# The scan of a Mamba block: GpSimd weighs the states of two neighbouring units in one operation instead of one

## The chip, the core and the metric

The program runs on one core of a Trainium2 chip. The metric is the device time of one execution in microseconds (us). Five engines take part, each with its own list of instructions: PE (TensorE, matrix products), DVE (VectorE), ACT (ScalarE), POOL (GpSimd) and SP, which here only issues transfers. They wait for each other through semaphores.

## The reference, cut to what matters

The program computes a tokenizer, a Mamba block, a small mixture of experts, an attention layer and a second mixture of experts, for 64 sequences of 248 steps. Only the recurrence of the Mamba block is touched:

```python
def step(h, inp):
    dt_t, B_t, C_t, u_t = inp
    dA = jnp.exp(dt_t[..., None] * A)
    h = dA * h + (dt_t * u_t)[..., None] * B_t[:, None, :]
    y = jnp.einsum('bds,bs->bd', h, C_t)
    return (h, y)
```

There are 256 channels and 16 states for each. For each state, `h` is a running sum along time. The output `y` is the sum over the 16 states of `h` times `C`.

## The kernel before, in words

The function `scan` runs 32 jobs. A job is a pair of sequences, 496 columns (2 times 248 steps). A job is cut into 16 units, called places, p = 0 to 15. A place holds two of the 16 states (one in each half of the 128 partitions) for one half of the channels, and it has two quarters, j = 0 and 1, of 64 channels each. One place is thus a tile of 128 partitions by 2 by 496 elements.

What is done for a place:

- ACT computes the decay factors by an exponential (`feed`, line 1081), one operation for each quarter, after the scan of the same quarter two places back.
- The drive, dt times u times B, comes from one of three engines. For odd places PE makes it (`make_drive`, line 1031); for places 6 and 14 POOL makes it (line 1235, tile `pdrive`); for the other six even places DVE makes it (line 1175, tile `drive`), just ahead of the scan of the place before.
- DVE scans each quarter (`run`, line 1197) and writes `state[p % 4]`. There are four tiles of states, so the scan of place p waits until the states of place p - 4 have been weighed (the semaphore `parted`).
- POOL weighs the states with C (`weigh`, line 1245): `part[p % 4]` is `state[p % 4]` times the second row of `bc[o]`, where `o` is `couple(p)`. It waits for both scans of the place (`scanned`) and until PE has summed `part` of four places back (`summed`).
- PE adds `part` to the output in PSUM (`add_up`, line 986).

Beside this POOL computes dt times u for the next job (line 1225, tile `dtu`) after place 4, and makes the drive of place p + 4 ahead of weighing place p, for p = 2 and 10. DVE multiplies the finished output of the job before by its gate (`gate`, line 1204, tile `gated`) after the scan of place 2; for that it waits until PE has added all 16 places of that job.

The order on each engine is written out in the loops `pair` of the engines' blocks; `all_jobs` repeats them. Nothing reorders it. SP reloads `bc` for the next job when `parted` has reached the last place that reads it (`refill`).

Two neighbouring places p and p + 1, p even, have the same half of the channels and the neighbouring tiles `bc[o]` and `bc[o + 1]`.

Of the kernel before, what the change touches and what calls it, by code (L numbers as in the profile page):

```python
# [5 lines left out]
ALU = mybir.AluOpType  # L6
# [117 lines left out]
def over_tiles(row, tiles):  # L124

    rows, width = row.shape
    return row.unsqueeze(1).broadcast_to([rows, tiles, width])
# [60 lines left out]
def number(t, s):  # L188
    return t * SLOTS + s
# [595 lines left out]
def scan(nc, io, spill, rates, mixed, ident):  # L785
# [22 lines left out]
    def couple(p):  # L808

        return (p // 4) * 2 + p % 2  # L810

    def half_of(p):

        return p % 4 // 2

    with Scope(nc, "scan") as sc:
# [7 lines left out]
                                                                                              "dtu"))  # L824
        twice_dt, twice_dtu = ([sc.sb(f"{n}{s}", [P, KH, 2, PAIR]) for s in slots] for n in ("twice_dt", "twice_dtu"))

        bc = [sc.sb(f"bc{o}", [P, 2, PAIR]) for o in range(len(ORDER))]
        drive = [sc.sb(f"drive{r}", [P, 2, PAIR]) for r in range(2)]
        pdrive = [sc.sb(f"pdrive{r}", [P, 2, PAIR]) for r in range(NPOOL)]
        state = [sc.sb(f"state{r}", [P, 2, PAIR]) for r in range(DEPTH)]  # L830
        part = [sc.sb(f"part{r}", [P, 2, PAIR]) for r in range(DEPTH)]
        gated = sc.sb("gated", [P, KH, PAIR])
        out_sb = [sc.sb(f"out_sb{s}", [P, ROWS * D]) for s in slots]
        decay_ps = [sc.bank(f"decay_ps{j}") for j in quarters]
# [22 lines left out]
        def counted(t, s, p):  # L857

            return number(t, s) * PLACES + p

        def scans(count, j):

            return (count + 2) * 2 + j + 1

        with nc.Block() as block:
            @block.sync
            def _(sp):
# [39 lines left out]
                def load_rates(t, s, o):  # L907

                    for i in range(2):
                        n = 2 * ORDER[o] + i  # L910
                        if o % 2:
                            sp.dma_start(bc[o][lanes[i], 1, :],
                                         rates[bass.ds(number(t, s), 1), n, 1, :].broadcast_to([D, PAIR])
                                         ).then_inc(bc_in[o], 16)
                        else:
                            sp.dma_start(bc[o][lanes[i], :, :].rearrange("p x c -> p (x c)"),
                                         rates[bass.ds(number(t, s), 1), n:n + 1].rearrange("a n x c -> (a n) (x c)")
                                         .broadcast_to([D, 2 * PAIR])).then_inc(bc_in[o], 16)

# [57 lines left out]
            def _(pe):  # L977
# [3 lines left out]
                def add_up(t, s, p):  # L981

                    pe.wait_ge(parted, counted(t, s, p) + 1)
                    pe.sem_inc(seen, 1)
                    for j in quarters:
                        last = pe.matmul(y_ps[lanes[j], half_of(p), 0:PAIR], fold[:, :], part[p % DEPTH][:, j, :],  # L986
                                         start=False, stop=(p in (PLACES - 3, PLACES - 1)), skip_group_check=True)
                    last.then_inc(summed, 1)

# [70 lines left out]
            def _(act):  # L1060
# [5 lines left out]
                def keep_b(t, s, m):  # L1066

                    act.wait_ge(bc_in[2 * m], (number(t, s) + 1) * 32)
                    before = sum(p < 4 * m for p in DVE_DRIVES)
                    if m or not is_job(t, s, 0):  # L1070
                        act.wait_ge(driven, number(t, s) * NDVE + before)
                    act.activation(b_ps[:, 0:PAIR], bc[2 * m][:, 0, :], ACT.Copy).then_inc(b_kept, 1)

                def feed(t, s, p):

# [77 lines left out]
            def _(dve):  # L1153
# [24 lines left out]
                def run(t, s, p):  # L1178
                    count = counted(t, s, p)
                    if p in POOL_DRIVES:  # L1180
                        at = POOL_DRIVES.index(p)
                        dve.wait_ge(pool_driven, number(t, s) * NPOOL + at + 1)
                        source = pdrive[at]
                    elif p in PE_DRIVES:
                        source = drive_ps
                    else:
                        dve.wait_ge(driven, number(t, s) * NDVE + DVE_DRIVES.index(p) + 1)
                        source = drive[p // 2 % 2]
                    if p >= DEPTH or not is_job(t, s, 0):

                        dve.wait_ge(parted, count - DEPTH + 1)
                    for j in quarters:
                        dve.wait_ge(decay_ready, count * 2 + j + 1)
                        if p in PE_DRIVES:
                            dve.wait_ge(pe_driven, (number(t, s) * NPE + PE_DRIVES.index(p)) * 2 + j + 1)
                        factor = decay_sb[j] if p in PE_DRIVES else decay_ps[j]
                        dve.tensor_tensor_scan(state[p % DEPTH][:, j, :], factor[:, 0:PAIR], source[:, j, 0:PAIR], 0.0,  # L1197
                                               ALU.mult, ALU.add).then_inc(scanned, 1)

                def gate(t, s):  # L1200
# [19 lines left out]
            @block.gpsimd  # L1220
            def _(pool):

                def step_times_input(t, s):
                    pool.wait_ge(ins_in[s], t * 32 + 32)
                    pool.tensor_tensor(dtu[s][:, :, :], steps[s][:, :, :], inner[s][:, :, :],
                                       ALU.mult).then_inc(dtu_ready, 1)

                def make_drive(t, s, p):

                    at, o = POOL_DRIVES.index(p), couple(p)  # L1230
                    pool.wait_ge(twice_dtu_in[s], t * 64 + 64)
                    pool.wait_ge(bc_in[o], (number(t, s) + 1) * 32)
                    if not is_job(t, s, 0):
                        pool.wait_ge(scanned, scans(counted(t, s, p) - PLACES, 1))
                    pool.tensor_tensor(pdrive[at][:, :, :], twice_dtu[s][:, half_of(p), :, :], over_tiles(bc[o][:, 0, :], 2),  # L1235
                                       ALU.mult).then_inc(pool_driven, 1)

                def weigh(t, s, p):
                    count, o = counted(t, s, p), couple(p)
                    pool.wait_ge(bc_in[o], (number(t, s) + 1) * 32)  # L1240
                    pool.wait_ge(scanned, scans(count, 1))
                    if p >= DEPTH or not is_job(t, s, 0):

                        pool.wait_ge(summed, count - DEPTH + 1)
                    pool.tensor_tensor(part[p % DEPTH][:, :, :], state[p % DEPTH][:, :, :],  # L1245
                                       over_tiles(bc[o][:, 1, :], 2), ALU.mult).then_inc(parted, 1)

                def pair(t, s):
                    for p in range(PLACES):
                        if p + LEAD in POOL_DRIVES:  # L1250
                            make_drive(t, s, p + LEAD)
                        weigh(t, s, p)
                        if p == EARLY + 1 and not is_job(t, s, PAIRS - 1):
                            step_times_input(*job_after(t, s))
                step_times_input(0, 0)
                all_jobs(pool, PAIRS, pair)
# [1507 lines left out]
```

## Time and profile before

| | us |
|---|---|
| Time, median of 3 runs (lowest, highest) | 3546.38 (3542.87, 3549.61) |
| The profiled execution's own time | 3546.25 |
| Its span in the profile | 3543.7 |
| PE busy, whole span | 2968.0 (84%) |
| DVE busy | 2504.9 (71%) |
| ACT busy | 2079.9 (59%) |
| POOL busy | 2053.7 (58%) |
| DVE scans (line 1197), 1024 operations | 1149.9 (575.2 + 430.4 + 144.3) |
| POOL weighs (line 1245), 512 operations | 1156.5 |

The shares are means over the whole span. The scan stage is the part from about 549 us (the first scan) to about 1922 us (the last gate), and the engines' load in it is another than in the span as a whole. In a timeline row, a merged group of operations counts from the first start to the last end; DVE and POOL start an operation a little before the one before it has ended, so the distance from start to start is shorter than the duration of one.

### The profile page before, as it was taken

The page shows a single profiled execution, that of the slowest core. Times are in us where ns is not written, and L with a number is a line of the kernel's source. Part 1 is how long each engine was busy: PE and PEld are TensorE (multiplying, and loading weights), DVE is VectorE, ACT ScalarE, POOL GpSimd, SP SyncE. Part 2 cuts the span into 40 slices and gives each one's busy share as a digit, 9 for nine tenths or more (in the row PEclk, how much of TensorE's full clock was granted, in tenths as well). Part 3 has the DMA queues.
Part 4 walks back from the last instruction along what each step waited for, and adds up shares of the span by engine and source line. Part 5 has one row for each costly group of instructions (what it writes and reads, how often), then busy time and mean ns, then how long its engine had stood idle before and what let it go on. Part 6 is the DMA issues. An engine that isn't in the chain of part 4 may idle for free. (4 is left out here: it accounts for less than half of the span.)

```text
span 3543.7 us, 87507 instructions
## 1 busy us (share of the span) xinstructions
PE 2968.0 (84%) x26826; PEld 1908.4 (54%) x26826; DVE 2504.9 (71%) x3668; ACT 2079.9 (59%) x4428; POOL 2053.7 (58%) x1279
## 2 busy tenths in 40 slices
PE   8968956778787777878775976999798985999999
PEld 4546644445444444544443764666576863555555
DVE  2447758999999999999996874444453355555665
ACT  2237867788788887888884753444343453343443
POOL 2228877999999999999997531222110121222222
PEclk9979978999999999999998967999898976999999
DMA  2225548666666666666662420101101123333332
GB/s 87 76 82 207 212 176 182 162 154 153 160 153 153 160 153 156 164 160 163 160 159 64 129 72 20 25 25 26 29 24 31 44 62 70 75 74 74 74 74 51
DMA packets 353388, 378.86 MB, mean 107 GB/s; under 512 B 192907, under 2 KB 310029, under 8 KB 349197
## 3 DMA queue, kind: packets, MB, share of 16 engines
q1 hardware_dynamic: 353292, 377.67, 41.7%
q8 instruction: 51, 0.84, 0.1%
q14 instruction: 45, 0.36, 0.0%
HBM read 261.21 MB, written 79.74 MB: 96 GB/s over the span
## 5 line engine op out<-in xcount | busy, mean ns | idle before, releaser
L1245 POOL TENSOR_TENSOR scan.part<-scan.state,scan.bc 128x992 f32<-128x992 f32 x512 | 1156.5, 2289 | 20.1 <-DVE scan.state L1197 19.5
L1031 PE MATMUL scan.drive_ps<-scan.diag,scan.dtuT 124*64 124x124 f32 x8192 | 541.3, 277 | 162.3 <-DVE scan.state L1197 143.7
L1031 PEld LDWEIGHTS scan.drive_ps<-scan.diag,scan.dtuT 124*64 124x64 f32 x8192 | 461.5, 139 | 344.8 <-issue 344.4
L986 PE MATMUL scan.y_ps<-scan.part,scan.fold 128*64 128x496 f32 x2048 | 517.7, 594 | 115.7 <-POOL scan.part L1245 115.3
L1197 DVE TENSOR_TENSOR_SCAN scan.state<-scan.decay_sb,scan.drive_ps 128x496 f32<-128x496 f32 x512 | 575.2, 1163 | 0.3 <-issue 0.3
L1081 ACT ACTIVATE scan.decay_sb<-scan.twice_dt,scan.a_neg 128x494 f32<-128x494 f32 x512 | 353.9, 704 | 168.7 <-DVE scan.state L1197 168.5
L1197 DVE TENSOR_TENSOR_SCAN scan.state<-scan.decay_ps,scan.drive 128x496 f32<-128x496 f32 x384 | 430.4, 1160 | 0.3 <-ACT scan.decay_ps L1081 0.3
L2688 POOL TENSOR_TENSOR moe2.accT<-moe2.accT,moe2.wy 128x256 f32<-128x256 f32 x217 | 157.5, 726 | 441.4 <-DVE moe2.wy L2655 441.4
L2612 ACT ACTIVATE moe2.hid<-moe2.hid_ps,moe2.b 128x256 f32<-128x256 f32 x496 | 208.3, 471 | 340.6 <-PE moe2.hid_ps L2561 340.6
L1081 ACT ACTIVATE scan.decay_ps<-scan.twice_dt,scan.a_neg 128x494 f32<-128x494 f32 x512 | 336.2, 665 | 58.8 <-DVE scan.state L1197 58.5
L1098 ACT ACTIVATE scan.diag<-keep.ident,scan.bT 124x124 f32<-124x124 f32 x1024 | 343.8, 384 | 36.8 <-DMA scan.bT<-rates 36.2
L2644 DVE TENSOR_SCALAR moe2.hid<-moe2.hid_ps,moe2.b 128x256 f32<-128x256 f32 x496 | 217.1, 479 | 190.3 <-PE moe2.hid_ps L2561 190.3
L986 PEld LDWEIGHTS scan.y_ps<-scan.part,scan.fold 128*64 128x64 f32 x2048 | 140.1, 137 | 297.8 <-issue 297.4
L2561 PE MATMUL moe2.hid_ps<-moe2.now,moe2.w 64*128 64x256 f32 x1984 | 283.9, 405 | 6.2 <-ACT moe2.now L2625 6.2
L2572 PE MATMUL moe2.y_ps<-moe2.hid,moe2.w 128*64 128x256 f32 x1984 | 270.7, 394 | 6.6 <-DVE moe2.hid L2644 6.6
L1175 DVE TENSOR_TENSOR scan.drive<-scan.b_ps,scan.twice_dtu 128x992 f32<-128x992 f32 x192 | 223.8, 1166 | 19.7 <-DMA scan.twice_dtu<-scan.dtu 19.7
L2561 PEld LDWEIGHTS moe2.hid_ps<-moe2.now,moe2.w 64*128 64x128 f32 x1984 | 172.7, 188 | 105.3 <-issue 90.3
L1994 ACT ACTIVATE moe1.a_sb<-moe1.a_ps,moe1.b 128x256 f32<-128x256 f32 x248 | 104.1, 471 | 152.3 <-PE moe1.a_ps L1934 152.3
L2572 PEld LDWEIGHTS moe2.y_ps<-moe2.hid,moe2.w 128*64 128x64 f32 x1984 | 121.0, 136 | 125.8 <-issue 89.8
L1197 DVE TENSOR_TENSOR_SCAN scan.state<-scan.decay_ps,scan.pdrive 128x496 f32<-128x496 f32 x128 | 144.3, 1168 | 12.2 <-POOL scan.part L1245 12.1
L597 PE MATMUL min.xs_ps<-min.x,min.taps 64*128 64x248 f32 x1024 | 130.9, 410 | 21.0 <-DVE min.half_b L709 13.4
L1235 POOL TENSOR_TENSOR scan.pdrive<-scan.twice_dtu,scan.bc 128x992 f32<-128x992 f32 x64 | 146.6, 2291 | 0.0
(292 smaller groups left out, 5001.3 us busy)
## 6 DMA issues: line engine op xcount, KB each, us to landing
scan.bc<-rates SPq DMA_DIRECT2D x256, 248.0 KB
spill<-min.kept SPq DMA_DIRECT2D x32, 992.0 KB, 3.9
scan.twice_dt<-spill SPq DMA_DIRECT2D x128, 248.0 KB, 6.1
scan.bc<-rates SPq DMA_DIRECT2D x256, 124.0 KB
scan.twice_dtu<-scan.dtu SPq DMA_DIRECT2D x128, 248.0 KB, 7.1
moe2.gates<-spread SPq DMA_DIRECT2D x62, 512.0 KB, 6.2
spill<-min.steps SPq DMA_DIRECT2D x32, 496.0 KB, 2.6
scan.inner<-spill SPq DMA_DIRECT2D x32, 496.0 KB, 3.6
```

Source lines behind the costliest of these rows:

```text
L986: last = pe.matmul(y_ps[lanes[j], half_of(p), 0:PAIR], fold[:, :], part[p % DEPTH][:, j, :], start=False, stop=(p in (PLACES - 3, PLACES - ...
L1031: last = pe.matmul(drive_ps[lanes[i], j, q * HALF:(q + 1) * HALF], dtuT[s][0:HALF, k, q, lanes[j]], diag[w][0:HALF, i, q, :], start=True, ...
L1081: act.activation((kept_decay if p in PE_DRIVES else decay)[j][:, :, 1:L], dt[:, :, 1:L], ACT.Exp, scale=a_neg[:, q, n:n + 1]).then_inc(dec ...
L1098: act.activation(diag[w][0:HALF, i, q, :], ident[0:HALF, 0:HALF], ACT.Copy, scale=bT[s][0:HALF, q, 2 * w + i:2 * w + i + 1]).then_inc(laid, 1)
L1175: dve.tensor_tensor(drive[p // 2 % 2][:, :, :], over_tiles(b_ps[:, 0:PAIR], 2), twice_dtu[s][:, half_of(p), :, :], ALU.mult).then_inc(driv ...
L1197: dve.tensor_tensor_scan(state[p % DEPTH][:, j, :], factor[:, 0:PAIR], source[:, j, 0:PAIR], 0.0, ALU.mult, ALU.add).then_inc(scanned, 1)
L1245: pool.tensor_tensor(part[p % DEPTH][:, :, :], state[p % DEPTH][:, :, :], over_tiles(bc[o][:, 1, :], 2), ALU.mult).then_inc(parted, 1)
L2561: last = pe.matmul(hid_ps[e % 2][a][:, k * COLS:(k + 1) * COLS], w1[rows[a], at:at + P], now[s][rows[a], :], start=True, stop=True, skip_g ...
L2572: last = pe.matmul(y_ps[e % 2][a * D:(a + 1) * D, 0:COLS], w2[:, e, k, :], hid[e % 2][k][:, a, :], start=(k == 0), stop=(k == KE - 1))
L2612: last = act.activation(hid[e % 2][k][:, 0, :], hid_ps[e % 2][0][:, k * COLS:(k + 1) * COLS], ACT.Relu, bias=b1[:, e, k:k + 1])
L2644: last = dve.tensor_scalar(hid[e % 2][k][:, 1, :], hid_ps[e % 2][1][:, k * COLS:(k + 1) * COLS], b1[:, e, k:k + 1], 0.0, ALU.add, ALU.max)
L2688: pool.tensor_tensor(accT[s][:, :], accT[s][:, :], wy[(s + e) % 2][:, :], ALU.add).then_inc(added, 1)
```

## The change

The lists of tiles `bc`, `state` and `part` become one tile each, with the tile's number as a dimension, so that two neighbours can be read as one operand. `weigh` then handles places p and p + 1 in one operation of 2 by 2 by 496 elements. It waits for the `bc` of both, for the scans of place p + 1, and until PE has summed both places of the two tiles that it overwrites. When it ends it raises `parted` by 2. There are still four tiles of states and four of parts. The loop of POOL takes every second place. The waits on `parted` by DVE, PE and SP keep their numbers.

```diff
-        bc = [sc.sb(f"bc{o}", [P, 2, PAIR]) for o in range(len(ORDER))]
+        bc = sc.sb("bc", [P, len(ORDER), 2, PAIR])
-        state = [sc.sb(f"state{r}", [P, 2, PAIR]) for r in range(DEPTH)]
-        part = [sc.sb(f"part{r}", [P, 2, PAIR]) for r in range(DEPTH)]
+        state = sc.sb("state", [P, DEPTH, 2, PAIR])
+        part = sc.sb("part", [P, DEPTH, 2, PAIR])
...
                 def weigh(t, s, p):
+
                     count, o = counted(t, s, p), couple(p)
-                    pool.wait_ge(bc_in[o], (number(t, s) + 1) * 32)
-                    pool.wait_ge(scanned, scans(count, 1))
+                    for one in (o, o + 1):
+                        pool.wait_ge(bc_in[one], (number(t, s) + 1) * 32)
+                    pool.wait_ge(scanned, scans(count + 1, 1))
                     if p >= DEPTH or not is_job(t, s, 0):
 
-                        pool.wait_ge(summed, count - DEPTH + 1)
-                    pool.tensor_tensor(part[p % DEPTH][:, :, :], state[p % DEPTH][:, :, :],
-                                       over_tiles(bc[o][:, 1, :], 2), ALU.mult).then_inc(parted, 1)
+                        pool.wait_ge(summed, count - DEPTH + 2)
+                    of = p % DEPTH
+                    rate = bc[:, o:o + 2, 1, :].unsqueeze(2).broadcast_to([P, 2, 2, PAIR])
+                    pool.tensor_tensor(part[:, of:of + 2, :, :], state[:, of:of + 2, :, :], rate,
+                                       ALU.mult).then_inc(parted, 2)
 
                 def pair(t, s):
-                    for p in range(PLACES):
+                    for p in range(0, PLACES, 2):
                         if p + LEAD in POOL_DRIVES:
                             make_drive(t, s, p + LEAD)
                         weigh(t, s, p)
```

The other lines of the diff only write `bc[:, o, ...]`, `state[:, p % DEPTH, ...]` and `part[:, p % DEPTH, ...]` for the same tiles.

The order of POOL's operations in the first job, between the dtu of this job and that of the next; x2 and x3 count repetitions, minus is before and plus after, and 128x992 or 128x1984 is the size of the result:

```order
 L1225 TENSOR_TENSOR scan.dtu<-scan.steps,scan.inner 128x992
-L1245 TENSOR_TENSOR scan.part<-scan.state,scan.bc 128x992 x2
-L1235 TENSOR_TENSOR scan.pdrive<-scan.twice_dtu,scan.bc 128x992
-L1245 TENSOR_TENSOR scan.part<-scan.state,scan.bc 128x992 x3
+L1249 TENSOR_TENSOR scan.part<-scan.state,scan.bc 128x1984
+L1235 TENSOR_TENSOR scan.pdrive<-scan.twice_dtu,scan.bc 128x992
+L1249 TENSOR_TENSOR scan.part<-scan.state,scan.bc 128x1984 x2
 L1225 TENSOR_TENSOR scan.dtu<-scan.steps,scan.inner 128x992
```

Five operations on one place each (0 to 4) have become three on two places each (0 to 5); the dtu of the next job now stands behind place 5 instead of place 4, and the drive still stands ahead of place 2.

DVE's order, at places 6 to 10 of the same job, is the same in both kernels; each scan row is one place (x2 is its two quarters), and `scan.drive` is the drive of the next even place:

```order
L1197 SCALAR_TENSOR_TENSOR scan.state<-scan.decay_ps,scan.pdrive 128x496 x2
L1175 TENSOR_TENSOR scan.drive<-scan.b_ps,scan.twice_dtu 128x992
L1197 SCALAR_TENSOR_TENSOR scan.state<-scan.decay_sb,scan.drive_ps 128x496 x2
L1197 SCALAR_TENSOR_TENSOR scan.state<-scan.decay_ps,scan.drive 128x496 x2
L1175 TENSOR_TENSOR scan.drive<-scan.b_ps,scan.twice_dtu 128x992
L1197 SCALAR_TENSOR_TENSOR scan.state<-scan.decay_sb,scan.drive_ps 128x496 x2
```

The rows are places 6, 7, 8 and 9, with the drives of 8 and 10 between them. Nothing moved here: what changed is when the semaphores of POOL that these scans wait for are raised.

## Rows read from the trace of the kernel before

**Rows 1.** The load of the engines from 618 to 1863 us.
```profile
core 0: us, PE busy (x) PEld busy (x) DVE busy (x) ACT busy (x) POOL busy (x), PEclk, DMA share, GB/s
618.00:1863.00 1245.00, 988.02 (x10011) 605.66 (x10008) 1232.85 (x1136) 1003.26 (x2125) 1245.00 (x554) 0.99 0.66 158
```

**Rows 2.** Waits from 640 to 1844 us: who for whom, total, times, longest.
```profile
PE scan.y_ps L986 <- POOL scan.part L1245: 102.2, 108, 1.2
...
DVE scan.state L1197 <- POOL scan.part L1245: 11.5, 28, 0.5
```

**Rows 3.** Line 1204 (the gate), first and last start, near both ends of the stage.
```profile
L1204 DVE TENSOR_TENSOR scan.gated<-scan.gates,scan.y_ps x2: 1158/1158/1158, 598.0 to 640.5; 128x992 f32<-128x992 f32 x2
...
L1204 DVE TENSOR_TENSOR scan.gated<-scan.gates,scan.y_ps x2: 1159/1174/1189, 1881.1 to 1921.7; 128x992 f32<-128x992 f32 x2
```

**Rows 4.** Timeline of POOL in one job: start, length, operation, count.
```profile
645.27 6.80 POOL L1245 TENSOR_TENSOR scan.part<-scan.state,scan.bc 128x992 f32<-128x992 f32 x3
652.03 2.29 POOL L1225 TENSOR_TENSOR scan.dtu<-scan.steps,scan.inner 128x992 f32<-128x992 f32 x1
654.27 11.30 POOL L1245 TENSOR_TENSOR scan.part<-scan.state,scan.bc 128x992 f32<-128x992 f32 x5
665.52 2.32 POOL L1235 TENSOR_TENSOR scan.pdrive<-scan.twice_dtu,scan.bc 128x992 f32<-128x992 f32 x1
667.78 15.81 POOL L1245 TENSOR_TENSOR scan.part<-scan.state,scan.bc 128x992 f32<-128x992 f32 x7
```

**Rows 5.** Timeline of DVE in the same job, in three pieces.
```profile
649.20 2.24 DVE L1197 TENSOR_TENSOR_SCAN scan.state<-scan.decay_ps,scan.pdrive 128x496 f32<-128x496 f32 x2
...
654.62 2.24 DVE L1197 TENSOR_TENSOR_SCAN scan.state<-scan.decay_ps,scan.drive 128x496 f32<-128x496 f32 x2
656.78 1.16 DVE L1175 TENSOR_TENSOR scan.drive<-scan.b_ps,scan.twice_dtu 128x992 f32<-128x992 f32 x1
657.86 2.25 DVE L1197 TENSOR_TENSOR_SCAN scan.state<-scan.decay_sb,scan.drive_ps 128x496 f32<-128x496 f32 x2
660.03 2.24 DVE L1197 TENSOR_TENSOR_SCAN scan.state<-scan.decay_ps,scan.drive 128x496 f32<-128x496 f32 x2
...
670.30 2.27 DVE L1197 TENSOR_TENSOR_SCAN scan.state<-scan.decay_ps,scan.pdrive 128x496 f32<-128x496 f32 x2 [0.45 <-POOL scan.part L1245]
...
675.74 2.24 DVE L1197 TENSOR_TENSOR_SCAN scan.state<-scan.decay_ps,scan.drive 128x496 f32<-128x496 f32 x2
...
683.32 1.16 DVE L1204 TENSOR_TENSOR scan.gated<-scan.gates,scan.y_ps 128x992 f32<-128x992 f32 x1
```

**Rows 6.** POOL's operations by shape, whole span: count, busy, mean ns, idle before.
```profile
L1245 POOL TENSOR_TENSOR scan.part<-scan.state,scan.bc 128x992 f32<-128x992 f32 x512 | 1156.5, 2289 | 20.1 <-DVE scan.state L1197 19.5 <-PE scan.y_ps L986 0.7
L2688 POOL TENSOR_TENSOR moe2.accT<-moe2.accT,moe2.wy 128x256 f32<-128x256 f32 x217 | 157.5, 726 | 441.4 <-DVE moe2.wy L2655 441.4
...
L1225 POOL TENSOR_TENSOR scan.dtu<-scan.steps,scan.inner 128x992 f32<-128x992 f32 x32 | 73.0, 2282 | 11.5 <-DMA scan.steps<-spill 11.5
...
L1482 POOL TENSOR_TENSOR mout.h1b<-mout.h,mout.ln_b 124x512 f32<-124x512 f32 x16 | 25.3, 1583 | 0.0
...
L1478 POOL TENSOR_TENSOR mout.x<-mout.mix,mout.xn 124x512 f32<-124x512 f32 x16 | 20.6, 1289 | 32.8 <-DMA mout.mix<-mixed 24.1 <-DVE mout.norm_cen L75 8.7
L1491 POOL TENSOR_TENSOR mout.h<-mout.y2g,mout.h1b 124x512 f32<-124x512 f32 x16 | 20.3, 1268 | 55.1 <-DVE mout.y2g L1466 55.1
```

**Rows 7.** The first weigh of the stage and the DVE operations beside it.
```profile
549.93 1.17 DVE L1197 TENSOR_TENSOR_SCAN scan.state<-scan.decay_ps,scan.drive 128x496 f32<-128x496 f32 x1
...
551.01 1.17 DVE L1175 TENSOR_TENSOR scan.drive<-scan.b_ps,scan.twice_dtu 128x992 f32<-128x992 f32 x1
551.24 2.28 POOL L1245 TENSOR_TENSOR scan.part<-scan.state,scan.bc 128x992 f32<-128x992 f32 x1 [18.50 <-DVE scan.state L1197]
```

**Rows 8.** Timeline of PE and, with it, DVE at 1000 us.
```profile
1000.30 2.25 DVE L1197 TENSOR_TENSOR_SCAN scan.state<-scan.decay_sb,scan.drive_ps 128x496 f32<-128x496 f32 x2
1002.47 2.24 DVE L1197 TENSOR_TENSOR_SCAN scan.state<-scan.decay_ps,scan.drive 128x496 f32<-128x496 f32 x2
...
1001.62 2.15 PE L1031 MATMUL scan.drive_ps<-scan.diag,scan.dtuT 124*64 124x124 f32 x32 [0.97 <-DVE scan.state L1197]
1003.56 1.86 PE L986 MATMUL scan.y_ps<-scan.part,scan.fold 128*64 128x496 f32 x8
```

More of the change, by code:

```diff
@@ L911, in load_rates @@
                         if o % 2:
-                            sp.dma_start(bc[o][lanes[i], 1, :],
+                            sp.dma_start(bc[lanes[i], o, 1, :],
                                          rates[bass.ds(number(t, s), 1), n, 1, :].broadcast_to([D, PAIR])
@@ L915, in load_rates @@
                         else:
-                            sp.dma_start(bc[o][lanes[i], :, :].rearrange("p x c -> p (x c)"),
+                            sp.dma_start(bc[lanes[i], o, :, :].rearrange("p x c -> p (x c)"),
                                          rates[bass.ds(number(t, s), 1), n:n + 1].rearrange("a n x c -> (a n) (x c)")
@@ L985, in add_up @@
                     for j in quarters:
-                        last = pe.matmul(y_ps[lanes[j], half_of(p), 0:PAIR], fold[:, :], part[p % DEPTH][:, j, :],
+                        last = pe.matmul(y_ps[lanes[j], half_of(p), 0:PAIR], fold[:, :], part[:, p % DEPTH, j, :],
                                          start=False, stop=(p in (PLACES - 3, PLACES - 1)), skip_group_check=True)
@@ L1071, in keep_b @@
                         act.wait_ge(driven, number(t, s) * NDVE + before)
-                    act.activation(b_ps[:, 0:PAIR], bc[2 * m][:, 0, :], ACT.Copy).then_inc(b_kept, 1)
+                    act.activation(b_ps[:, 0:PAIR], bc[:, 2 * m, 0, :], ACT.Copy).then_inc(b_kept, 1)
                 def feed(t, s, p):
@@ L1196, in run @@
                         factor = decay_sb[j] if p in PE_DRIVES else decay_ps[j]
-                        dve.tensor_tensor_scan(state[p % DEPTH][:, j, :], factor[:, 0:PAIR], source[:, j, 0:PAIR], 0.0,
+                        dve.tensor_tensor_scan(state[:, p % DEPTH, j, :], factor[:, 0:PAIR], source[:, j, 0:PAIR], 0.0,
                                                ALU.mult, ALU.add).then_inc(scanned, 1)
@@ L1234, in make_drive @@
                         pool.wait_ge(scanned, scans(counted(t, s, p) - PLACES, 1))
-                    pool.tensor_tensor(pdrive[at][:, :, :], twice_dtu[s][:, half_of(p), :, :], over_tiles(bc[o][:, 0, :], 2),
+                    pool.tensor_tensor(pdrive[at][:, :, :], twice_dtu[s][:, half_of(p), :, :], over_tiles(bc[:, o, 0, :], 2),
                                        ALU.mult).then_inc(pool_driven, 1)
```

## The prediction

> **What bounds the kernel now.** I read the load of the engines by stretch first, then the waits in the scan stage, then the timelines of POOL and DVE over one job. The page's mean of 58% for POOL misleads: from 618 to 1863 us POOL is busy 1245.00 of 1245 us, with no gap at all, and DVE 1232.85, or 99% [rows 1]. PE has 988 and ACT 1003 of the 1245. So POOL is the bound of this stage and DVE is one per cent behind it.
>
> The waits say the same: DVE waits for POOL's weighing 28 times, about once a job, 11.5 us in all, and PE waits for it 108 times, 102.2 us in all, while POOL itself has no gap [rows 1, 2]. The reader should see both sides there, since a wait by DVE alone doesn't tell whether POOL is slow or merely late.
>
> The rhythm of a job is the distance between two gates. From 640.5 to 1881.1 us there are 29 of them: 1240.6 / 29 = 42.78 us [rows 3]. POOL does 19 operations in it (16 weighs, 2 drives, 1 dtu). Seven weighs take 15.81 us from the first start to the last end; less the last one's 2.29 that is 13.52 / 6 = 2.253 us from start to start [rows 4, 6], and 19 x 2.253 = 42.8. This accounts for the whole job, so the period is POOL's sum.
>
> DVE's sum: one scan of a place takes 656.78 - 654.62 = 2.16 us, one drive 657.86 - 656.78 = 1.08 [rows 5]. Sixteen places, six drives and a gate of about 1.08 make 34.6 + 7.6 = 42.2 us. With four tiles in the ring, DVE runs ahead by up to four places and absorbs what POOL's extra operations delay.
>
> **The change part by part.**
>
> *What it removes on POOL.* Eight operations of 1984 elements stand for 16 of 992. No row shows 1984 elements, so I take the size from the line through two rows: 256 elements take 726 ns and 992 take 2289, so (2289 - 726) / 736 = 2.124 ns for an element and 182 ns for an operation [rows 6]. Then 1984 elements take 182 + 4214 = 4396 ns, and from start to start 4.36 us (2289 against 2253 shows an overlap of 0.036). Two separate ones take 4.51, so a pair saves 0.15 and a job 1.2 us. POOL's sum falls to 8 x 4.36 + 3 x 2.25 = 41.6 us, below DVE's 42.2. Bounds for the pair: with the steepest fixed cost that the rows allow (from 512 elements at 1289 ns and 992 at 2289: 2.083 ns for an element) it is 4.32. Above, if nothing is saved, it is 4.51; and the factor now has four runs of 496 instead of two. An operand of eight short runs costs 1583 against 1268 ns [rows 6], 39 ns for a run, while the present two runs of the weighs cost almost nothing (2289 against 2282 for dtu). Four runs at 39 ns would give 4.51 + 0.16 = 4.67. I take 4.36, as the nearest rows speak for it.
>
> The Trainium skill (GPSIMD Engine Reference, Performance versus the Vector engine) has a two-input operation of 2048 fp32 elements at 4497 ns on GpSimd. Less 64 elements that is an estimate of some 4.36 us as a duration, 4.33 from start to start; the 2289 ns of 992 elements here lies on the same line [rows 6]. By the page the sum below would be about 4 us lower.
>
> *What it adds: waits.* A weigh may start only after the second place of the pair is scanned, and the first state is released only when both are weighed. The ring of four tiles is now a ring of two pairs. DVE can scan pair k + 2 only after pair k is weighed, and POOL can weigh pair k + 2 only after it is scanned. I follow the ring over half a job, with pairs numbered 0 to 7:
>
> 1. DVE scans pairs 3 and 4 (places 6 to 9). Pair 4 with the drive between its scans takes 660.03 - 654.62 = 5.41 us, pair 3 654.62 - 649.20 = 5.42 [rows 5]. Together 10.83.
> 2. From DVE's step to the start of a weigh: the scan of 549.93 gives way to the next DVE operation at 551.01, and the weigh that waited starts at 551.24 [rows 7]: 0.23.
> 3. POOL weighs pair 4: 4.36.
> 4. POOL makes the drive of place 14, which stands ahead of pair 5: 2.25. It can't be made earlier, since POOL works in order.
> 5. POOL weighs pair 5: 4.36.
> 6. From POOL's step to the scan that waited: POOL's operation of 667.78 gives way at 670.03 and the scan starts at 670.30 [rows 4, 5]: 0.27. The end of a merged row is good to a few hundredths only; I take 0.25.
> 7. The scan of place 14, pair 7, starts. It needs the tiles of pair 5.
>
> Sum: 10.83 + 0.23 + 4.36 + 2.25 + 4.36 + 0.25 = 22.28 us. The second half is the same chain: pairs 7 and 0 are scanned (each again two places and one drive), pair 0 is weighed, the drive of place 6 is made, pair 1 weighed, and pair 3 starts. So a job takes at least 2 x 22.28 = 44.56 us. Each engine's own sum (41.6 and 42.2) is below it: both idle, and neither can catch up, because the ring holds only two pairs. Before, a job was 42.78. The loss is 1.78 us a job, and 32 x 1.78 = 57.0 us. The first and the last job count in full, since the first weigh is later by a place and the last interval before was only 40.6 us [rows 3], at DVE's pace.
>
> *What is beside the chain, and what cover it has.* The dtu stands between pairs 2 and 3 on POOL: from the end of pair 1 to the start of pair 4 POOL needs 4.36 + 2.25 + 4.36 = 10.97, and the way through DVE takes 0.25 + 10.83 + 0.23 = 11.31. Cover 0.34; it is gone if a pair takes over 4.53. The gate stands in pair 1 on DVE: from the end of scanning pair 0, DVE needs 5.41 + 1.08 for pair 1 and 0.23 for the handoff, together 6.72, and POOL comes free after 0.23 + 4.36 + 2.25 = 6.84. Cover about 0.1. The gate's own wait: after the last scan of a job (675.74) it starts at 683.32, 7.58 later [rows 5]. The last pair is weighed 0.23 + 4.36 after that scan, PE adds both places in 1.86 [rows 8], and with 0.2 for each of two handoffs this is 6.85. Cover 0.7. PE's sums for a weigh: the scan of 1000.30 gives way at 1002.47, PE ends its drive at 1003.77 and the sums at 1005.42, 2.95 later [rows 8]; the next weigh of those tiles needs two more places scanned, 4.3 later. Reloads of `bc` are issued for the next job, some 40 us ahead, and cost nothing. ACT's exponentials wait on scans alone and follow DVE.
>
> *Sum.* 3546.25 (the profiled execution, at the median of the runs, 3546.38) + 57.0 = 3603 us.
>
> The Trainium skill (Perfetto Trace Analysis, Optimizing Scalar/DVE Operations) has two rules that point in opposite ways: larger operations help where the engine is saturated, and where an engine makes others idle without being saturated, breaking operations up can let work be completed sooner. Before, POOL is the saturated one [rows 1], and by the first rule the 1.2 us a job would be won; by the second the time goes the way of the sum above.
>
> **The rivals.**
>
> *Gain: the ring doesn't matter, DVE becomes the bound.* For it: POOL is the bound by 0.6 us a job and is relieved of 1.2. Then the job takes DVE's 42.2 to 42.3, the gain is 0.5 x 32 = 16 us, and the time 3530. Against it: the chain needs 27.12 + 4 pair operations; to reach 42.78 a pair would have to take 3.92 us, or 1.97 ns for an element, while even the flattest line above, with its fixed cost left out altogether, has 2.083 for an element, 4.13 for a pair. 5%.
>
> *No change.* POOL's pair at about 3.9, or handoffs that cost nothing together with a pair of 4.1. 3%: 3546.
>
> *Slower on the other side of the cover: the runs cost 39 ns each.* The pair takes 4.67. Above 4.53 the dtu comes into the chain: the half with it is 4 x 4.67 + 2 x 2.25 = 23.2, the other 11.31 + 2.25 + 2 x 4.67 = 22.9. A job takes 46.1, and the time is 3546 + 32 x 3.3 = 3652. 10%.
>
> *A second wait joins: the gate.* If PE's sums come 0.7 us later than I work out, the gate of each job waits, DVE's pair 1 ends later, and its cover of 0.1 is gone at once; each 0.5 us lost there costs 16 us, so 3620. 7%.
>
> **How the numbers follow.** The chain as worked out has 75%, its own range 3588 to 3620: a pair of 4.32 to 4.51 gives 44.4 to 45.2 a job, +52 to +77, and handoffs shorter by 0.1 each take off 13. The range for 8 in 10 runs from 3580 to 3636 and leaves out the gain, no change, and the dearest runs. About 0.2%, 7 us, is what a measurement of this kernel tells from no change. Faster by more than that 5%, within it 3%, slower 92%.
>
> **What would show it.** Right: in the new trace a weigh is near 4.39 us; POOL has gaps now, two or three a job, ended by DVE's scans, and is below 95% of the stage; DVE waits for POOL at place 14 and less at place 6, about 2.3 us a job in all (44.56 less 42.2), and for nobody else; gates are 44.6 apart. Wrong: gates at 42.3 apart with DVE without waits (the gain), POOL still without a gap (runs that cost), or a wait of the gate for PE's sums.

## The result: 3618 us, 2.0% slower, and the profile after

The changed kernel takes 3618.04 us (median of 4 runs, 3613.89 to 3618.99) against 3547.56 before, a ratio of 1.0198 with a 95% interval of 1.0181 to 1.0216. That is 70.5 us slower; 57 were forecast, and 3603 us. The time is inside the range given, and 15 us above the value.

The load of the engines inside the scan stage in the changed kernel, by stretch:

```profile
core 0: us, PE busy (x) PEld busy (x) DVE busy (x) ACT busy (x) POOL busy (x), PEclk, DMA share, GB/s
640.00:1900.00 1260.00, 988.19 (x9665) 628.27 (x9667) 1195.19 (x1096) 970.56 (x2049) 1170.88 (x310) 0.95 0.64 150
```

The waits in the same stretch, who for whom, us in total, times and the longest:

```profile
PE scan.y_ps L986 <- POOL scan.part L1249: 117.8, 80, 2.5
POOL scan.part L1249 <- DVE scan.state L1197: 84.3, 83, 1.6
...
DVE scan.state L1197 <- POOL scan.part L1249: 52.5, 51, 1.6
...
ACT scan.diag L1098 <- DMA scan.bT<-rates: 50.1, 28, 3.1
...
DVE scan.state L1197 <- ACT scan.decay_sb L1081: 7.7, 5, 1.6
...
DVE scan.gated L1204 <- PE scan.y_ps L986: 2.9, 4, 0.8
```

Set this against [rows 1, 2]. POOL was busy without a gap and is now at 93%; DVE was at 99% and is at 95%. POOL waits for DVE 83 times and DVE for POOL 51 times, where DVE alone had 11.5 us of waits. The five waits of DVE that the view puts down to ACT are waits for POOL as well: they are the scans of place 14 in five jobs, which do not read `decay_sb`, and each starts 0.21 us after POOL has ended a pair, as in the other jobs. So DVE waits 60.2 us for POOL. When two engines wait for each other in turns and neither is full, the bound is no engine but the room between them. POOL's weighs in the page's list of groups (count, busy, mean ns, idle before):

```profile
L1249 POOL TENSOR_TENSOR scan.part<-scan.state,scan.bc 128x1984 f32<-128x1984 f32 x256 | 1123.9, 4401 | 120.2 <-DVE scan.state L1197 115.7
```

The gates, with the first and the last start:

```profile
L1204 DVE TENSOR_TENSOR scan.gated<-scan.gates,scan.y_ps x32: 1160/1165/1189, 604.9 to 1995.7; 128x992 f32<-128x992 f32 x32
```

The pair operation takes 4401 ns; the line through 256 and 992 elements had given 4396. So POOL's busy time did fall, by 33 us (1156.5 to 1123.9 on the weighs) [rows 6]. From the first gate to the last there are 31 jobs: (1995.7 - 604.9) / 31 = 44.86 us each, against (1921.7 - 598.0) / 31 = 42.70 before [rows 3].

Half a job on the timelines of DVE and POOL, the chain of the forecast:

```profile
973.46 2.27 DVE L1197 TENSOR_TENSOR_SCAN scan.state<-scan.decay_ps,scan.pdrive 128x496 f32<-128x496 f32 x2 [0.61 <-POOL scan.part L1249]
...
982.15 2.25 DVE L1197 TENSOR_TENSOR_SCAN scan.state<-scan.decay_sb,scan.drive_ps 128x496 f32<-128x496 f32 x2
984.44 2.27 DVE L1197 TENSOR_TENSOR_SCAN scan.state<-scan.decay_ps,scan.drive 128x496 f32<-128x496 f32 x2
...
995.85 2.27 DVE L1197 TENSOR_TENSOR_SCAN scan.state<-scan.decay_ps,scan.pdrive 128x496 f32<-128x496 f32 x2 [1.57 <-POOL scan.part L1249]
...
984.62 4.40 POOL L1249 TENSOR_TENSOR scan.part<-scan.state,scan.bc 128x1984 f32<-128x1984 f32 x1 [0.39 <-DVE scan.state L1197]
988.98 2.30 POOL L1235 TENSOR_TENSOR scan.pdrive<-scan.twice_dtu,scan.bc 128x992 f32<-128x992 f32 x1
991.23 8.75 POOL L1249 TENSOR_TENSOR scan.part<-scan.state,scan.bc 128x1984 f32<-128x1984 f32 x2
```

The scan of place 6 starts at 973.46. Place 9 is scanned from 982.15; its two quarters take 2.17, so it gives way at 984.32. POOL starts pair 4 at 984.62, the drive of place 14 at 988.98, pair 5 at 991.23 and is done with it 4.36 later, at 995.59; the scan of place 14 starts at 995.85. From 973.46 to 995.85 are 22.39 us; 22.28 were forecast.

### The profile page after: what moved, and what is told of

It reads as the page before. It is cut to its first block and busy times, and to the rows that moved or that the text cites. A ratio compares the mean times of both kernels' runs of the same rounds, so it can differ in the third digit from the quotient of the medians.

```text
span 3616.4 us, 87221 instructions
## 1 busy us (share of the span) xinstructions
PE 3008.6 (83%) x26826; PEld 1954.2 (54%) x26826; DVE 2513.3 (69%) x3668; ACT 2082.6 (58%) x4428; POOL 2020.4 (56%) x1023
## 5 line engine op out<-in xcount | busy, mean ns | idle before, releaser
L1249 POOL TENSOR_TENSOR scan.part<-scan.state,scan.bc 128x1984 f32<-128x1984 f32 x256 | 1123.9, 4401 | 120.2 <-DVE scan.state L1197 115.7
L1031 PE MATMUL scan.drive_ps<-scan.diag,scan.dtuT 124*64 124x124 f32 x8192 | 569.3, 287 | 176.3 <-DVE scan.state L1197 155.1
L1031 PEld LDWEIGHTS scan.drive_ps<-scan.diag,scan.dtuT 124*64 124x64 f32 x8192 | 491.7, 146 | 356.9 <-issue 355.8
L986 PE MATMUL scan.y_ps<-scan.part,scan.fold 128*64 128x496 f32 x2048 | 525.9, 618 | 134.6 <-POOL scan.part L1249 134.6
L986 PEld LDWEIGHTS scan.y_ps<-scan.part,scan.fold 128*64 128x64 f32 x2048 | 155.4, 143 | 304.3 <-issue 304.0
L329 PE MATMUL tok.feat_ps<-tok.xt,tok.w 128*64 128x496 f32 x576 | 140.9, 648 | 10.9 <-DMA tok.xt<-xT 10.9
```

The costliest lines, as they stand in the source:

```text
L1031: last = pe.matmul(drive_ps[lanes[i], j, q * HALF:(q + 1) * HALF], dtuT[s][0:HALF, k, q, lanes[j]], diag[w][0:HALF, i, q, :], start=True, ...
L1249: pool.tensor_tensor(part[:, of:of + 2, :, :], state[:, of:of + 2, :, :], rate, ALU.mult).then_inc(parted, 2)
```

## The experiments

All times are medians beside runs of the kernel before on the same chip (3543.8 to 3547.6 us). "A job" is the distance from the first to the last gate in the profiled execution, divided by 31.

| | us | ratio to before (95%) | a job, us |
|---|---|---|---|
| before | 3547.6 | | 42.70 |
| the changed kernel | 3618.0 | 1.0198 (1.0181 to 1.0216) | 44.86 |
| e5: tiles moved only | 3547.2 | 0.9999 (0.9989 to 1.0008) | 42.67 |
| e3: late start only | 3553.2 | 1.0022 (1.0012 to 1.0031) | 42.83 |
| e4: late start and late release, two operations | 3628.1 | 1.0230 (1.0214 to 1.0245) | 45.22 |
| e6: changed, POOL's drives 6 places ahead | 3592.8 | 1.0126 (1.0111 to 1.0142) | 44.14 |
| e7: changed, two pairs weighed one by one | 3572.9 | 1.0070 (1.0054 to 1.0085) | 43.49 |
| e1: changed, eight tiles of states | 3555.5 | 1.0023 (1.0013 to 1.0033) | 42.72 |
| e2: before, eight tiles of states | 3546.2 | 0.9998 (0.9989 to 1.0007) | 42.71 |
| e8: changed, PE kept busy | 3621.3 | 1.0207 (1.0193 to 1.0221) | 45.01 |
| e10: changed, other order on PE | 3614.1 | 1.0198 (1.0184 to 1.0212) | 44.79 |
| e9: e1 with that order | 3548.7 | 1.0013 (1.0004 to 1.0022) | 42.72 |
| e11: e9 with the gate later | 3646.2 | 1.0278 (1.0264 to 1.0292) | 45.85 |
| e12: one place in each operation, order of e11 | 3573.0 | 1.0074 (1.0060 to 1.0087) | 43.44 |

**The change taken apart: e5, e3, e4.** The changed `weigh` does four things: the tiles lie elsewhere, the first weigh of a pair starts later, the first state is released later, and two operations are one. e5 does the first alone:

```diff
-                    for p in range(0, PLACES, 2):
+                    for p in range(PLACES):
...
-                        weigh(t, s, p)
+                        weigh_one(t, s, p)
```

`weigh_one` has the waits and the operation of the kernel before, on the new tiles.

> The changed kernel's tiles (one tile each for bc, states and parts), but POOL's loop, waits and operations of the kernel before. Theory: where the tiles lie costs nothing, 3547 us within 0.2%, 42.8 a job. Rival (the new places of the tiles slow an engine): over 3555 us, with longer operations on one engine.

It is the kernel before to 0.1%. Where the tiles lie costs nothing. e3 adds the late start; its edit to the changed kernel:

```diff
-                    pool.tensor_tensor(part[:, of:of + 2, :, :], state[:, of:of + 2, :, :], rate,
-                                       ALU.mult).then_inc(parted, 2)
+                    pool.tensor_tensor(part[:, of, :, :], state[:, of, :, :], over_tiles(bc[:, o, 1, :], 2),
+                                       ALU.mult).then_inc(parted, 1)
+                    pool.tensor_tensor(part[:, of + 1, :, :], state[:, of + 1, :, :],
+                                       over_tiles(bc[:, o + 1, 1, :], 2), ALU.mult).then_inc(parted, 1)
```

> The changed kernel's waits and tiles, but two operations of one place each, and each raises the semaphore by one when it ends. Only the late start is left: the first waits for the second scan of the pair. Theory (the late release is what costs): POOL's 19 operations bound the job again at 42.8 to 42.9, some 8 us in all at the start of the stage: 3550 to 3556. Rival (the late start costs, since the first weigh begins one scan later): a job of about 44.8 or more, 3618 or more.

6.6 us are the whole price of the late start, as the theory had it. e4 takes the `then_inc` from the first of the two operations and raises the semaphore by 2 after the second:

```diff
-                                       ALU.mult).then_inc(parted, 1)
+                                       ALU.mult)
...
-                                       over_tiles(bc[:, o + 1, 1, :], 2), ALU.mult).then_inc(parted, 1)
+                                       over_tiles(bc[:, o + 1, 1, :], 2), ALU.mult).then_inc(parted, 2)
```

> As e3, but the semaphore is raised by two at the end of the second operation: late start and late release together, without the pair operation. Theory: the chain with 2 x 2.253 = 4.51 in place of 4.36 for a pair, 0.15 x 4 = 0.6 us a job more than the changed kernel: 45.3 to 45.4 a job and about 3637 us. Rival (the waits cost nothing, the large operation does): about 3550.

3628 us: between e3 and e4 nothing differs but the moment at which `parted` is raised for the first place of a pair, 2.25 us later, and it costs 75 us. Both DVE, for the tile of states, and PE, for the part, wait on `parted`; that it is DVE's side which costs is settled by e1 below, where only the states get more tiles. This also prices the operation on its own: the changed kernel is 10 us faster than e4, so the merged operation gains, as it should, and the release behind it loses seven times as much. 3637 had been expected, with a job of 45.3 to 45.4; the pairs of e4 are 4.50 from start to start and its job is 45.22. A load row of e3 shows POOL again at 99.9%:

```profile
640.00:1844.00 1204.00, 948.53 (x9674) 587.88 (x9670) 1188.90 (x1096) 968.00 (x2052) 1202.36 (x534) 0.99 0.66 157
```

**The chain, one link at a time: e6 and e7.** If the loss is the chain of scans, pair, drive, pair, then taking POOL's drive out of its middle must pay by what POOL's gaps can hide.

```diff
-    LEAD = 4
+    LEAD = 6
```

> The changed kernel with POOL's two drives made six places ahead instead of four: ahead of places 0 and 8 instead of 2 and 10, where POOL waits 1.0 and 0.4 us for DVE. Theory: the drive of 2.25 us leaves the chain between two weighs and lies partly in POOL's gaps; by the same chain a job takes about 44.2 instead of 44.75, 17 us less than the changed kernel: 3600 us. Rival (the number of places in the ring alone decides, whatever POOL does between): 3618.

A job takes 44.14, and 44.2 was expected; the time is 3593, 25 us less than the changed kernel where 17 were expected. Here no job is long: all are within 0.05 us of 44.17 but the last, which is shorter. POOL's timeline in e6, where the two pairs follow each other now:

```profile
977.16 2.29 POOL L1235 TENSOR_TENSOR scan.pdrive<-scan.twice_dtu,scan.bc 128x992 f32<-128x992 f32 x1
979.41 8.74 POOL L1249 TENSOR_TENSOR scan.part<-scan.state,scan.bc 128x1984 f32<-128x1984 f32 x2
988.65 4.40 POOL L1249 TENSOR_TENSOR scan.part<-scan.state,scan.bc 128x1984 f32<-128x1984 f32 x1 [0.50 <-DVE scan.state L1197]
994.11 4.41 POOL L1249 TENSOR_TENSOR scan.part<-scan.state,scan.bc 128x1984 f32<-128x1984 f32 x1 [1.05 <-DVE scan.state L1197]
```

The drive stands ahead of the two pairs, not between them; what is left of POOL's gaps in a job is smaller. e7 instead releases the first state behind the drive early:

```diff
+    SINGLE = (2, 10)
...
-                        weigh(t, s, p)
+                        if p in SINGLE:
+                            weigh_one(t, s, p)
+                            weigh_one(t, s, p + 1)
+                        else:
+                            weigh(t, s, p)
```

> The changed kernel, but places 2, 3, 10 and 11, the pairs behind POOL's drives, are weighed one by one with the waits of the kernel before. Theory: place 10 is released 2.2 us before place 11, so the scan of place 14 needn't wait for the whole pair; a job takes about 43.5, and the time is 3572 to 3580. Rival: if the loss is that of the large operations in general, six of eight remain and the time is near 3600.

3573 us and 43.49 a job, both as expected. Two of eight pairs carry 45 of the 70 us. So most of the loss sits at two places of a job and isn't spread evenly over the large operations; 25 us stay with the other six pairs.

**More room: e1 and e2.** e1 gives the ring four pairs:

```diff
+    RING = 8
...
-        state = sc.sb("state", [P, DEPTH, 2, PAIR])
+        state = sc.sb("state", [P, RING, 2, PAIR])
...
-                        dve.wait_ge(parted, count - DEPTH + 1)
+                        dve.wait_ge(parted, count - RING + 1)
```

> The changed kernel with eight tiles of states instead of four; the parts keep four. Theory (the ring of two pairs is the loss): DVE may run four pairs ahead, the chain over two pairs is gone, and a job falls to DVE's own sum, 42.3 us instead of 44.8. Against the kernel before (42.8 a job) this is 0.5 x 32 = 15 us faster: about 3533 us; DVE without waits for POOL, POOL with gaps. Rival (the operation on two places is itself the loss, by its pattern or by holding up DVE or PE): the job stays near 44.8 and the time near 3618.

Most of the loss is gone, 63 of 70 us, and DVE waits no more for POOL. But the gain that should have appeared did not: 3555, not 3533. e2 is the same ring under the kernel before:

```diff
-        state = [sc.sb(f"state{r}", [P, 2, PAIR]) for r in range(DEPTH)]
+        state = [sc.sb(f"state{r}", [P, 2, PAIR]) for r in range(RING)]
```

> The kernel before, one place in each operation, with eight tiles of states. Theory (POOL's 19 operations are the bound of the kernel before, at 42.8 a job): nothing is gained, 3547 us within 0.2%, and POOL stays without a gap. Rival (the kernel before already lost time to its ring of four, and any gain of e1 is the ring's and not the pairing's): the job falls towards 42.3 and the time to about 3533.

3546 us, the same as before, with POOL busy 1202.99 of 1204 us: the ring of four cost the kernel before nothing. In e1 the jobs are not all alike. Some take 42.23 us, which is DVE's own sum, and most of the others 42.8 to 43.5. In one of the long ones, on the timelines of PE and DVE:

```profile
982.75 1.74 PE L987 MATMUL scan.y_ps<-scan.part,scan.fold 128*64 128x496 f32 x4 [2.47 <-POOL scan.part L1251]
984.22 2.96 PE L1032 MATMUL scan.drive_ps<-scan.diag,scan.dtuT 124*64 124x124 f32 x32
...
986.18 2.27 DVE L1198 TENSOR_TENSOR_SCAN scan.state<-scan.decay_sb,scan.drive_ps 128x496 f32<-128x496 f32 x2 [0.83 <-PE scan.drive_ps L1032]
```

The load by stretch in e1 around it (the column before the last two is the granted clock):

```profile
core 0: us, PE busy (x) PEld busy (x) DVE busy (x) ACT busy (x) POOL busy (x), PEclk, DMA share, GB/s
978.00:982.00 4.00, 1.88 (x8) 0.57 (x8) 4.00 (x4) 3.10 (x8) 4.00 (x2) 1.00 0.53 144
982.00:986.00 4.00, 3.25 (x22) 2.31 (x24) 3.36 (x4) 3.54 (x8) 4.00 (x2) 0.62 0.20 47
```

PE stood 2.47 us waiting for the parts of place 12. After that the granted clock is 0.62 on the mean of four microseconds, so most of them were at the lower level, 1.2 GHz; it was 1.00 while PE idled. Adding one place takes 1.74 instead of 1.03 us and the drive of the next job's place 1, queued behind it, 2.96 instead of 2.15 [rows 8]. DVE waits 0.83 for it. This is not one case only: all 16 jobs of e1 above 42.8 us have such a late drive, and each time the granted clock was 0.58 to 0.67 in the four microseconds before.

**The clock and PE's order: e8, e10, e9.** The changed kernel has the same thing at another place. Its jobs are 44.77 apart, but five of the 31 are at 45.4 to 46.0. One of them, on PE and DVE:

```profile
1006.13 3.48 PE L986 MATMUL scan.y_ps<-scan.part,scan.fold 128*64 128x496 f32 x8 [2.42 <-POOL scan.part L1249]
...
1009.65 1.19 DVE L1204 TENSOR_TENSOR scan.gated<-scan.gates,scan.y_ps 128x992 f32<-128x992 f32 x1 [0.70 <-PE scan.y_ps L986]
```

And by stretch:

```profile
core 0: us, PE busy (x) PEld busy (x) DVE busy (x) ACT busy (x) POOL busy (x), PEclk, DMA share, GB/s
1003.00:1006.00 3.00, 0.71 (x4) 0.00 (x0) 3.00 (x4) 2.26 (x6) 2.98 (x1) 1.00 0.00 0
1006.00:1010.00 4.00, 3.87 (x18) 1.82 (x20) 3.30 (x4) 3.31 (x8) 2.99 (x1) 0.57 0.61 151
```

The sums of places 14 and 15 come after an idle stretch of 2.42 us and run at a granted 0.57: 3.48 us instead of 1.86 [rows 8]. That is more than the 0.7 of cover that the gate had. Over all jobs of the stage the two go together: in the five long jobs the last sums ran at a granted clock of 0.52 to 0.55 and the gate waited 0.5 to 0.8 us; in all others but the last job of all, whose gate always waits, the clock in these sums was 0.73 to 1.00 and the gate did not wait. e8 tried to fill the idle stretch with work, e10 to remove it by order.

```diff
-                            make_drive(*job_after(t, s), 1)
+                            make_drive(*job_after(t, s), 1, 2)
```

In e8 the products of that one drive are made twice before the semaphore is raised (`make_drive` repeats its loop by the last argument, an edit not shown here).

> The changed kernel, but PE makes the drive of place 1 of the next job twice over (the same products, the same result) ahead of adding place 13, so that it is at work in most of the 2.5 us in which it waited for the last parts of the job. Theory (the five or six jobs that took 45.5 to 46.0 instead of 44.8 lost it because the clock had fallen to its lower level just when PE added places 14 and 15, 3.4 us instead of 1.9, and the gate waited): the granted clock of the stage rises from 0.95, the gate waits no more, 0.8 us less in each of five jobs, about 4 us less than 3618. Rival (the long jobs have another cause, as the transfer of bT that ACT waits for): they stay, and the time stays or grows.

A miss for the time: 3621. The gate's waits are gone, which was the theory's part, but the doubled drive itself is now late for DVE, 11 times between 640 and 1900 us by up to 0.6 us, and 12 jobs are at 45.4 to 45.6. The experiment replaced one wait by another and can't tell the price. e10 only moves the drive ahead of place 12:

```diff
-                        if p == PLACES - 3 and not final:
+                        if p == PLACES - 4 and not final:
                             make_drive(*job_after(t, s), 1)
```

> The changed kernel with four tiles and only that order on PE: the drive of place 1 of the next job ahead of adding place 12. PE then adds places 12 and 13 while POOL weighs 14 and 15, and its wait before place 14 shrinks from 2.4 to some 0.6 us. Theory (the five or six long jobs are the clock, which falls in that wait and makes the last sums late for the gate): the gate's waits go, the jobs are at 44.8 throughout, and the time is 3 to 5 us less than the changed kernel, 3613 to 3615. Rival (the long jobs come from ACT's wait for bT): they stay, with DVE waiting for ACT's decay.

No job after the third is above 44.80, the gate waits for nothing, and a job is 44.79 on the mean instead of 44.86. PE's row at the same place shows why:

```profile
1003.54 1.88 PE L986 MATMUL scan.y_ps<-scan.part,scan.fold 128*64 128x496 f32 x8 [1.89 <-POOL scan.part L1249]
```

The wait before the last sums is 1.89 here, not the 0.6 that I had worked out, and the sums ran at full speed. Over the whole stage the clock is 0.95 as before, so the order didn't cure the clock; it took the slow stretches away from the one place that matters. The time, 3614 against 3618, is in the expected 3613 to 3615, but that says nothing: beside its own runs of the kernel before the ratio is 1.0198, exactly that of the changed kernel. What e10 shows is in the jobs of its profile, 0.07 us each on the mean. Then e9, e1 with that order:

> As e1 (eight tiles of states), but PE makes the drive of place 1 of the next job ahead of adding place 12 instead of place 13. In e1 PE stood 2.5 us waiting for the parts of place 12, the granted clock fell, and the drive queued behind them came 0.8 us late for DVE in every second job. Theory (ring and pairing are right and the order on PE took the gain back): the drive comes in time, nearly every job takes DVE's 42.23 us, and the time is 16 us under the kernel before: 3530 to 3534. Rival (with DVE and POOL this close, another wait takes its place, or the 8 us of e1 lie ahead of the stage): a mean job of 42.6 or more and 3545 to 3555.

The rival was right: 3549 us and 42.72 a job, the same as e1 in a job. The drive is in time everywhere, and the wait has gone to the gate:

```profile
DVE scan.gated L1205 <- PE scan.y_ps L987: 9.5, 14, 1.1
DVE scan.state L1198 <- ACT scan.decay_ps L1082: 1.9, 5, 1.1
```

About half the jobs take 42.25 us and the others mostly 42.6 to 43.6. In the long ones that the gate makes long, the sums of places 14 and 15 follow a wait of some 2 us and run at a lowered clock (0.57 on the mean of 810 to 814 us in one of them), as above.

**One step further: e11 and e12.** e11 puts the gate one place later, to give those sums 2.2 us more:

```diff
-                    if not is_job(t, s, 0):
-                        project(*job_before(t, s))
                     make_drive(t, s, LAG)
+                    if not is_job(t, s, 0):
+                        project(*job_before(t, s))
...
-                        if p == EARLY + 1 and not first:
+                        if p == EARLY + 2 and not first:
                             start_sum(t, s)
...
-                        if p == EARLY - 1 and not is_job(t, s, 0):
+                        if p == EARLY and not is_job(t, s, 0):
                             gate(*job_before(t, s))
```

> e9 with more room for the last sums of a job: DVE's gate stands behind the scan of place 3 instead of 2, PE makes the drive of place 5 ahead of the projection that waits for the gate, and ACT starts the next sum one place later. Theory (with eight tiles every job takes DVE's 42.23 us unless the gate waits for PE's sums, which a fallen clock made 0.8 us late in every second job; 2.2 us more room cover that): jobs at 42.2 to 42.3 throughout, 0.5 x 32 = 16 us under the kernel before: 3528 to 3533. Rival (a new wait takes its place, ACT's decay of place 5 or PE's drive behind the later gate): a mean job of 42.6 or more, 3543 to 3550.

The worst of all, 3646 us, where 3528 to 3533 had been expected. The waits in the stage:

```profile
POOL scan.part L1251 <- PE scan.y_ps L987: 109.2, 25, 6.0
PE scan.y_ps L987 <- ACT scan.y_ps L1113: 85.2, 28, 4.9
DVE scan.state L1198 <- PE scan.drive_ps L1032: 61.8, 52, 2.9
```

And ACT's timeline in one job:

```profile
1018.81 0.69 ACT L1099 ACTIVATE scan.diag<-keep.ident,scan.bT 124x124 f32<-124x124 f32 x2 [3.75 <-DMA scan.bT<-rates]
1019.41 1.25 ACT L1113 ACTIVATE scan.y_ps<-scan.inner,scan.d_par 128x496 f32<-128x496 f32 x2
1020.60 1.25 ACT L1082 ACTIVATE scan.decay_ps<-scan.twice_dt,scan.a_neg 128x494 f32<-128x494 f32 x2
```

At place 5 ACT lays out the diagonals of the next job, and for that it waits 3.75 us for the transfer of `bT`. I had moved the start of the next sum behind this wait. PE's first sums of the job wait for it, POOL waits for PE, and the next decay is late for DVE. I had read the wait of ACT for `bT` as harmless, since in the kernel before nobody stood behind it.

> The same ring of eight states and the same order on DVE, PE and ACT as e11, but one place in each of POOL's operations. Theory: POOL's 19 operations remain the bound, 42.75 a job and 3543 to 3548 us, so that a gain of e11 is the pairing's. Rival (the gain of e11 comes from the order alone): the same time as e11.

3573 us: the same order costs the kernel with single operations 27 us, where e11 loses 100. So the order alone explains about a quarter of e11's loss; the rest comes only with order and pairs together. POOL waits 109.2 us for PE's sums in e11 and 25.0 in e12. The parts kept four tiles in both, which is two pairs in e11; whether that makes the difference was not tried. No version tried here beats the kernel before.

## Why the forecast was right in its mechanism and 15 us short

- *What bounds the kernel: right.* POOL was the bound before; e2 shows that nothing was lost in its ring, and the ring alone gives nothing.
- *The pair operation: right.* 4401 ns for 4396; the estimate of 4.36 us for its duration that stood beside it, taken from a figure 35 ns under the line of rows 6 and not on it, was 0.04 short. The factor's four runs of 496 cost nothing, the upper bound of 39 ns for a run was far off.
- *The chain: right.* 22.39 us on the timeline for 22.28. Its own range of 3588 to 3620 was set a little narrower than its terms give: 3546 + 52 - 13 is 3585, and 3546 + 77 is 3623. e3 and e4 isolate the late release as its cause, e6 and e7 move single links by what the chain says (44.14 for 44.2 and 43.49 for 43.5 a job), e1 takes the loss away by room.
- *The handoff from DVE to POOL: too small.* I took 0.23 us from the first weigh of the stage [rows 7]. Inside the loop it is 984.62 - 984.32 = 0.30. Two in a job make 0.14 us, and the first scan after a wait takes 0.02 to 0.03 longer; the jobs are 44.77 apart, not 44.56. That is 0.21 x 31 = 6.5 us. Counted from the end of a scan the same 0.07 shows: the weighs of the changed kernel that waited for one start 0.22 us after it on the median, the first weigh of [rows 7] 0.15 after it. Whether the longer handoff is the register instruction and the second wait that stand before a weigh in the loop was not tried.
- *The gate's cover: this step failed.* I found a cover of 0.7 us, with PE's sums at 1.86, a row at full clock, and gave the rival 7%. With pairs, PE's waits before the sums grew to 2.4 us, the clock was down in the sums behind some of them, and five jobs became 0.6 to 1.2 us longer, some 4 us together, or 3.5 when the 0.16 that each next job is shorter is taken off. The mean granted clock of the stage fell from 0.99 [rows 1] to 0.95. I had asked when PE's sums can start, but not whether they keep their speed once PE waits longer. The forecast had named this wait as a rival and as a sign of being wrong; it came in five jobs of 31, not in each.
- *The rest.* The profiled executions differ by 4.0 us ahead of the first scan (552.8 against 548.8), where nothing was changed; e5 has the like, 4.7 us, in its profile and no difference in its time, and e1 and e9, which have the same code there, differ by 5.5, so I take this as the spread of executions. The last interval took 44.1 us instead of 40.6, 3.5 more where the forecast counted 1.8, and from the first scan to the first gate it is 52.1 against 49.2, 2.9 more where it again counted 1.8. With the handoff and the long jobs this makes up the 13 us by which the stage is above the forecast, 70 for 57.
- *Waits.* DVE waits at places 14 and 6, as forecast, 60.2 us in 1260, or 2.1 a job for the 2.3 forecast. "And for nobody else" was wrong by 2.9 us for the sums and one wait of 0.8.
- *The rival of a gain* is refuted as it stood; but the misses of e1 and e9 show that it does not come even with room for the states. Relieved of POOL, DVE is 0.5 us a job away from PE's sums, PE's drive and the clock. What the 5 to 9 us are by which e1 is above the kernel before at an equal job was not settled: in its profile 5.0 lie ahead of the first scan and 1.7 between it and the first gate.

The Trainium skill (Perfetto Trace Analysis, Optimizing Scalar/DVE Operations) says of ScalarE and VectorE that larger operations can improve throughput if the engine is saturated. On GpSimd here the busy time fell by 33 us, but the throughput did not rise, since with pairs POOL was no longer saturated. The same section says that where such an engine is not saturated but makes others idle, breaking instructions up may allow work to be completed sooner. The traces agree: releasing the first place of a pair on its own, e3 against e4, is worth 75 us.

## What to carry to other kernels

Merging operations lengthens the time until the first result is released; count the ring between producer and consumer in units of that release, not in tiles. A ring of four tiles was enough for single operations and too short for pairs, by 2.0 us in 42.8. Write the chain round the ring (scans, handoff, operation, whatever stands between, operation, handoff) and compare it with each engine's own sum before merging. And an engine that ran at its full clock on a steady stream of work, here PE, can lose some of it when the stream becomes bursts: 0.95 on the mean of the stage instead of 0.99.

## What the runs showed of the hardware

- A two-input operation of GpSimd is linear from 256 to 1984 elements within 0.2%: 726, 2289 and 4401 ns, some 180 ns for the operation and 2.124 for an element. That the factor is read in four runs of 496 (two rows, each twice), while states and parts are one run of 1984, cost nothing measurable.
- PE's granted clock fell to about half in sums right after waits of 2.0 to 2.5 us between sums, but not after each of them: in the changed kernel the sum at 686.07 followed a wait of 2.46 us and took 1.05 us, the one at 692.06 followed 2.41 and took 3.44. Nor did a fall need so long a wait: in e2 the granted clock was 0.72 from 846 to 850 us, and none of PE's waits in the 20 us before was longer than 1.61 us.

```profile
686.07 1.05 PE L986 MATMUL scan.y_ps<-scan.part,scan.fold 128*64 128x496 f32 x4 [2.46 <-POOL scan.part L1249]
...
692.06 3.44 PE L986 MATMUL scan.y_ps<-scan.part,scan.fold 128*64 128x496 f32 x8 [2.41 <-POOL scan.part L1249]
```
